# Hashed attention: the four one-hots of a chunk go to TensorE as accumulating operands, and the values run in four column strips

### Which function is being tuned?

```python
def _lsh_attend(qk, v, rotations, bucket_size, n_hashes):      # bucket_size 4, n_hashes 4, head width 16
    bm, t, d = qk.shape                                          # 64 sequences x 8 heads, 128 tokens
    n_buckets = t // bucket_size
    rotated = jnp.einsum('btf,fhi->bhti', qk, rotations)
    rotated = jnp.concatenate([rotated, -rotated], axis=-1)
    buckets = jnp.argmax(rotated, axis=-1)
    ...
    sticker = jnp.argsort(buckets_and_t, axis=-1)
    undo_sort = jnp.argsort(sticker, axis=-1)
    st = sticker % t
    ...
    bk = bqk / norm
    bk = _look_one_back(bk)                                      # a chunk sees itself and the chunk before
    bv = _look_one_back(bv)
    bkv_t = jnp.concatenate([bq_t, jnp.roll(bq_t, 1, axis=1)], axis=2)
    dots = jnp.einsum('bnie,bnje->bnij', bq, bk) * d ** (-0.5)
    self_mask = bq_t[:, :, :, None] == bkv_t[:, :, None, :]
    dots = jnp.where(self_mask, SELF_ATTN_VAL, dots)
    dots_lse = jax.nn.logsumexp(dots, axis=-1, keepdims=True)
    probs = jnp.exp(dots - dots_lse)
    bo = jnp.einsum('bnij,bnje->bnie', probs, bv)
    ...
    w = jnp.exp(logits - jax.nn.logsumexp(logits, axis=1, keepdims=True))
    return jnp.sum(o * w, axis=1)                                # over the 4 hashes
...
h = h + _L1_attn_ref(_layernorm(h, axis=-1), ...)                # the layer around it; Wout and b_out close it
```

### What does the change do?

The two sums on VectorE that made `am` from `hot` are gone, and so is `am`. The four one-hots are kept in a ring of four units. The window product is now four matmuls that accumulate in the same bank, one for each one-hot, and the counts are four accumulating matmuls per head instead of one. The product with the values is split for each head into four matmuls, each with 32 columns of `pT` as weights, that write the four 32-partition strips of the bank.

```diff
--- before.py
+++ after.py
@@ -26,6 +26,7 @@
 HEADS = 8
 DH = P // HEADS
 VOCAB = 44
+STRIPS = [slice(32 * c, 32 * c + 32) for c in range(4)]
 LN_EPS = 1e-5
 
 
@@ -1621,8 +1622,7 @@
         va = q.sb("va", [P, G, HEADS, V])
         places = q.sb("places", [P, CHUNK, G * HEADS], BF16)
         ramp16 = q.sb("ramp16", [P, P], BF16)
-        hot = q.sb("hot", [P, CHUNK, 4, P], BF16)
-        am = q.sb("am", [P, 4, 4, P], BF16)
+        hot = q.sb("hot", [P, 4, CHUNK, 4, P], BF16)
         wm = q.sb("wm", [P, 2, 4, P], BF16)
         absent = q.sb("absent", [P, 2, 4, P], BF16)
         z = q.sb("z", [P, 2, 4, P])
@@ -1720,8 +1720,10 @@
                         eng.wait_ge(am_ready, i * UNITS + u + 1)
                         if u:
                             eng.wait_ge(wm_ready, i * UNITS + u)
-                        t.matmul(s.ps[7][:, :], shift16[:, :], am[:, u % 4, :, :].rearrange("p n t -> p (n t)"),
-                                 start=True, stop=True).then_inc(w_done, 1)
+                        for m in range(CHUNK):
+                            mm = t.matmul(s.ps[7][:, :], shift16[:, :], hot[:, u % 4, m, :, :].rearrange("p n t -> p (n t)"),
+                                          start=m == 0, stop=m == CHUNK - 1)
+                        mm.then_inc(w_done, 1)
 
                     def dots(u):
 
@@ -1746,8 +1748,9 @@
                             keep_busy(nc, s, 5 - u % 2, 3)
                         eng.wait_ge(wm_ready, i * UNITS + u + 1)
                         for n in range(4):
-                            mm = t.matmul(s.ps[5 - u % 2][:, n * P:(n + 1) * P], am[:, u % 4, n, :], wm[:, u % 2, n, :],
-                                          start=True, stop=True)
+                            for m in range(CHUNK):
+                                mm = t.matmul(s.ps[5 - u % 2][:, n * P:(n + 1) * P], hot[:, u % 4, m, n, :], wm[:, u % 2, n, :],
+                                              start=m == 0, stop=m == CHUNK - 1)
                         mm.then_inc(c_done, 1)
 
                     def turn(u):
@@ -1767,7 +1770,9 @@
                         for n, b, tile, k in heads(u):
                             head = 4 * tile + k // 2
                             at = ((b % 2) * HEADS + head) * V
-                            mm = t.matmul(s.ps[6][:, at:at + V], pT[:, u % 2, n, :], va[:, b, head, :], start=True, stop=True)
+                            for strip in STRIPS:
+                                mm = t.matmul(s.ps[6][strip, at:at + V], pT[:, u % 2, n, strip], va[:, b, head, :],
+                                              start=True, stop=True, tile_position=(0, strip.start))
                         mm.then_inc(pv_done, 1)
 
                     window(0)
@@ -1875,15 +1880,13 @@
                     for m in range(CHUNK):
 
                         four = places[:, m, :].rearrange("p (b k) -> p b k", k=HEADS)[:, 2 * two:2 * two + 2, 2 * r:2 * r + 2]
-                        c.done(v.tensor_tensor(hot[:, m, :, :].rearrange("p (o t) n -> p o t n", o=2),
-                                               bc(ramp16[:, :].unsqueeze(1).unsqueeze(1), [P, 2, 2, P]),
-                                               bc(four.unsqueeze(3), [P, 2, 2, P]), ALU.is_equal))
-                    c.settle()
-                    c.done(v.tensor_tensor(hot[:, 0:2, :, :], hot[:, 0:2, :, :], hot[:, 2:4, :, :], ALU.add))
-                    c.settle()
-                    c.tell(v.tensor_tensor(am[:, u % 4, :, :], hot[:, 0, :, :], hot[:, 1, :, :], ALU.add),
-                           am_ready, i * UNITS + u + 1)
-                    c.settle()
+                        ins = v.tensor_tensor(hot[:, u % 4, m, :, :].rearrange("p (o t) n -> p o t n", o=2),
+                                              bc(ramp16[:, :].unsqueeze(1).unsqueeze(1), [P, 2, 2, P]),
+                                              bc(four.unsqueeze(3), [P, 2, 2, P]), ALU.is_equal)
+                        if m < CHUNK - 1:
+                            c.done(ins)
+                        else:
+                            c.tell(ins, am_ready, i * UNITS + u + 1)
 
                 def norms(c, i):
 
@@ -1895,14 +1898,14 @@
 
                 f.dve(eng, 0)
 
-                early = Chain(eng, own_early, 0, 2 + 2 * (CHUNK + 1))
+                early = Chain(eng, own_early, 0, 2 + 2 * (CHUNK - 1))
                 fetch(early, 0)
                 chunks(early, 0, 0)
                 chunks(early, 0, 1)
                 norms(early, 0)
                 early.close()
                 with eng.Fori(0, s.groups) as i:
-                    c = Chain(eng, own, i, 5 + (CHUNK + 1) * UNITS + 3)
+                    c = Chain(eng, own, i, 5 + (CHUNK - 1) * UNITS + 3)
 
                     def finish(two):
```

### Where does the old version spend its time?

The page is one execution under the profiler, slowest core; times in us unless marked ns, Lnnn a source line. Parts: engine busy times, 40 slices in busy tenths (PEclk is TensorE's granted clock), DMA queues, the critical chain, the costliest instruction groups (busy, mean ns, idle before and its releaser), DMA issues. The chain is left out here.

```text
span 8594.6 us, 107373 instructions
## 1 busy us (share of the span) xinstructions
PE 5297.2 (62%) x36392; PEld 4048.2 (47%) x36459; DVE 4716.8 (55%) x11971; ACT 2088.1 (24%) x4914; POOL 1379.9 (16%) x1403
## 2 busy tenths in 40 slices
PE   5777777768322220277777636888875656656585
PEld 3666666656211110145455435566564544445453
DVE  2556665562599999866666634344442333333545
ACT  1333333322000000033333212122123233332221
POOL 0000000016400000011111155111133000000155
PEclk9777777767655555577777668888867555555587
DMA  2000000005200000000000036000034111121144
GB/s 100 0 0 0 0 0 0 0 2 174 74 1 1 1 4 3 1 0 0 0 0 0 0 113 195 6 0 0 0 109 129 45 54 59 46 68 46 30 157 132
DMA packets 228098, 332.80 MB, mean 39 GB/s; under 512 B 33559, under 2 KB 145119, under 8 KB 226143
## 3 DMA queue, kind: packets, MB, share of 16 engines
q1 hardware_dynamic: 165727, 227.49, 8.7%
q0 software_dynamic: 28672, 58.78, 2.3%
q10 hardware_dynamic: 33408, 42.48, 1.4%
HBM read 197.00 MB, written 131.63 MB: 38 GB/s over the span
## 5 line engine op out<-in xcount | busy, mean ns | idle before, releaser
L509 POOL DMA_INDIRECT moe_ygot<-slot_y,moe_slot x448 | 427.3, 954 | 434.7 <-DMA slot_y<-moe_ybuf 231.3
L499 POOL DMA_INDIRECT slot_x<-moe_xn,moe_slot x448 | 433.6, 968 | 236.2 <-issue 135.2
L587 PE MATMUL bank<-moe_xT,moe_wbuf 128*128 128x256 f32 (+1 forms) x1296 | 442.2, 476 | 0.8 <-issue 0.6
L1081 PE MATMUL bank<-nys_yt,nys_um 128*128 128x128 f32 (+1 forms) x3072 | 394.9, 295 | 77.4 <-DVE nys_um L1291 77.4
L1081 PEld LDWEIGHTS bank<-nys_yt,nys_um 128*128 128x128 f32 x3072 | 389.9, 211 | 83.5 <-DVE nys_um L1291 83.5
L595 PEld LDWEIGHTS bank<-moe_wbuf,moe_hid 128*128 128x128 f32 x2960 | 366.4, 192 | 50.4 <-issue 43.1
L595 PE MATMUL bank<-moe_wbuf,moe_hid 128*128 128x128 f32 x2960 | 367.5, 275 | 0.0
L171 PE MATMUL bank<-const_ident 128*128 128x1 bf16 x353 | 65.0, 184 | 452.1 <-DVE lsk_hot L1511 247.4
L1291 DVE SCALAR_TENSOR_TENSOR nys_um<-nys_yt,nys_two 64x256 f32<-64x256 f32 x768 | 322.4, 420 | 38.2 <-ACT nys_yt L1162 17.1
L1878 DVE TENSOR_TENSOR lsa_hot<-lsa_ramp,lsa_places 128x512 bf16<-128x512 bf16 x520 | 325.0, 686 | 2.4
L833 DVE COPY moe_ybuf<-bank 128x256 f32<-128x256 f32 (+1 forms) x232 | 123.1, 531 | 364.1 <-PE bank L595 364.0
(11 more groups left out here) (453 smaller groups left out, 12942.4 us busy)
## 6 DMA issues: line engine op xcount, KB each, us to landing
e_dram<-rel_e_out SPq DMA_DIRECT2D x64, 640.0 KB
rel_e_in<-e_dram SPq DMA_DIRECT2D x256, 128.0 KB
moe_wbuf<-in_moe_pack SPq DMA_DIRECT2D x94, 256.0 KB
moe_wbuf<-in_moe_pack SPq DMA_DIRECT2D x46, 514.0 KB
moe_xbuf<-slot_x SPq DMA_DIRECT2D x92, 256.0 KB
slot_y<-moe_ybuf ACTq DMA_DIRECT2D x92, 256.0 KB
moe_xbuf<-slot_x SPq DMA_DIRECT2D x140, 128.0 KB
slot_y<-moe_ybuf ACTq DMA_DIRECT2D x140, 128.0 KB
```

What stands on the lines that cost most here:

```text
L499: nc.gpsimd.indirect_dma_start(out=s.xs[p][0:BLOCKS[p][1] * B, :], out_offset=bass.IndirectOffsetOnAxis(ap=slot[:, p, t:t + 1], axis=0), i ...
L509: nc.gpsimd.indirect_dma_start(out=ygot[:, n % Y_GOT, :], out_offset=None, in_=s.ys[p][0:BLOCKS[p][1] * B, :], in_offset=bass.IndirectOffs ...
L587: t.matmul(s.ps[LANES[k % len(LANES)]][:, 0:B], wbuf[:, g % W_BUFS, c * P:(c + 1) * P], xT[:, g % 2, 0:B], start=True, stop=True).then_inc ...
L1081: mm = t.matmul(s.ps[1 + b][:, k * 2 * M:k * 2 * M + width * M], um[:, b * K + k, :, :].rearrange("p h m -> p (h m)"), yt[:, b * K + k, 0: ...
```

### How fast was the old version?

| what | value |
|---|---|
| median of 3 runs | 8617.28 us (8598.88 to 8664.02) |
| profiled execution: its time, its span | 8596.47 us, 8594.6 us |
| mean granted TensorE clock over the span | 0.683 |
| TensorE matmul busy, share | 5297.2 us, 62% |
| weight loads busy, share | 4048.2 us, 47% |
| VectorE busy, share | 4716.8 us, 55% |
| ScalarE busy, share | 2088.1 us, 24% |
| GpSimd busy, share | 1379.9 us, 16% |
| one-hots of `lsh_attend`, first and last start | 3588.5 us, 4892.9 us |
| 4000 to 4200 us of the span: TensorE, VectorE, ScalarE, GpSimd busy | 147.79, 131.96, 66.68, 34.37 us |
| the same stretch: granted clock | 0.73 |

### What did the forecast say?

VectorE was taken as the limit by little, with TensorE close behind. Per group 6.2 us more made 99 us, less 49 us from the clock: 8617 + 50 = 8667 us, range 8550 to 8780.

### What happened to the run time?

Change in run time: -0.53%.

The change made the kernel a little faster: 8578.9 us median (8550.57 to 8616.6, 20 runs) against 8626.64 us (8598.88 to 8664.02, 20 runs) beside it, a ratio of 0.9947 (95% interval 0.9932 to 0.9963). The forecast was 8667 us, slower. The profiled executions do not show the difference by themselves: 8594.6 us of span before and 8600.9 us after, since the first lies at the low end of its kernel's runs and the second in the upper half of its own.

| stage, us in the profiled execution | before | after |
|---|---|---|
| hashed attention, first to last start of a one-hot | 1304.4 | 1213.2 |
| mean granted clock in it | 0.74 | 0.86 |
| TensorE matmul busy in it | 967.04 | 949.97 |
| VectorE busy in it | 854.50 | 699.10 |
| relative attention, first to last start on `rel_prob` | 1358.1 | 1407.4 |

The account below looks back on a forecast made before the run.

Parts of the forecast that it names:

- 6.2 us a group net: Hashed-attention loop, per group: 2.3 + 2 x 2.1 + 4 x 0.3 - 1.1 - 0.4 us slower, 99 us in 16 groups.
- the clock gives back 3 us: Mid-group in hashed attention: busier matmuls keep the clock up for a third of 10 us, 49 us in all.
- The step that failed first: Hashed-attention units: VectorE loses about 1.2 us of sums each; only the normalisation unit gives back 1.1 us a group.
- which waits for VectorE's sums: A group's first unit, at half clock: TensorE's +2.1 us was taken as hidden in its wait for VectorE.
- Its own other way: Opposite case: TensorE's additions fit its waits, shorter VectorE chain and steadier clock take 5 us off each group: 8537 us.
- The second step: Product with the values, per full-clock unit: eight passes costing 1.4 us become 32 strip passes costing about 0.6 us.
- the last values: Values product at a group's end: the cheaper strips give back 0.4 us per group.
- The third step: TensorE's extra window and count matmuls double to 3.0 us at half clock, less 0.9 for values: +2.1 us.
- the chain ahead of a group's loop: Window, dots and counts before the loop, serial at half clock: +2.3 us per group.
- two slow units: Half-clock units at a group's start and after the front's normalisation where +2.1 us each is not hidden.
- Nothing else is touched: Outside the hashed-attention loop (some 1,304 us of the span): no change was booked for any other stage.

### Why was the prediction wrong?

The prediction said 8667 us, 50 us slower, with a range of 8550 to 8780 us. The kernel took 8578.9 us against 8626.64 us, so the range held it and the direction was wrong. It went: the two sums that VectorE loses are worth little, because TensorE is nearly as long in each unit; the change costs 6.2 us a group net, and the clock gives back 3 us. That the time lies inside the range is luck: 49 us were lost in a stage that the forecast did not consider, the relative attention, and without them it would be some 8530 us (an estimate, 8578.9 less 49.3), below the range.

**The main cause.** The gain comes from the two sums that VectorE no longer makes, together with the cheaper product with the values, and both are larger than forecast; half of it is lost in another stage. (A stage is the part of the run that one layer takes; the hashed attention has 16 groups of eight units.) In the hashed attention the time fell from 1304.4 to 1213.2 us, 91 us. With the sums left out and TensorE given no more to do than before, which leaves three of the four one-hots out of the computation, that stage took 1219.1 us. With the complete change but the sums kept on VectorE beside it, it took 1339.4 us. With only the product with the values put into strips it took 1246.1 us, with only the one-hots moved to TensorE 1320.7 us. So the sums are worth 85 us, TensorE's additional matmuls cost 102 us, and the strips give 107 us beside them.

**The step that failed first: what VectorE's sums are worth.** They were booked at 1.1 us a group, in the one unit that holds the next group's normalisation, on the ground that in a full-clock unit TensorE waited only 1.34 us for VectorE. That holds for such a unit: its period was 5.76 us before (4277.09 to 4282.85) and 5.74 us after (4249.91 to 4255.65). But a group has few of them. Without the sums and with TensorE as before, a group of eight units fell from 80.84 to 75.56 us, 5.3 us. 1.64 us each were gained between the first write of the group's padded keys (`kpad`) and VectorE's first product of exponentials and counts, and between the first two of these products (13.32 to 11.68 and 7.32 to 5.68 us), 0.85 us in the unit with the normalisation, and 1.3 us behind the last one; the other steps gave and took less than 1 us each. The first product of a group shows why. Timeline before (start us, us, engine, line, operation, idle before):

```profile
4257.63 1.49 PE L165 MATMUL bank<-const_ones,const_ident 128*128 128x512 bf16 x3
...
4260.66 1.14 DVE L1882 TENSOR_TENSOR lsa_hot<-lsa_hot 128x1024 bf16<-128x1024 bf16 x1
4261.83 0.42 DVE L1884 TENSOR_TENSOR lsa_am<-lsa_hot 128x512 bf16<-128x512 bf16 x1
4262.29 0.69 DVE L1952 TENSOR_TENSOR lsa_z<-bank,lsa_z 128x512 f32<-128x512 f32 x1
4263.03 0.42 PEld L1759 LDWEIGHTS bank<-const_ident,lsa_z 128*128 128x128 f32 x4 [2.81 <-DVE lsa_z L1952]
```

VectorE is at the end of the chain here: the large sum took 1.14 us, where its mean is 747 ns, the second sum followed it, the product after them, and TensorE's loads then had waited 2.81 us. The same place after:

```profile
4233.08 0.81 PE L166 MATMUL bank<-const_ones,const_ident 128*128 128x512 bf16 x3
...
4234.02 2.49 DVE L1883 TENSOR_TENSOR lsa_hot<-lsa_ramp,lsa_places 128x512 bf16<-128x512 bf16 x4
...
4236.54 0.69 DVE L1955 TENSOR_TENSOR lsa_z<-bank,lsa_z 128x512 f32<-128x512 f32 x1
4237.29 0.42 PEld L1762 LDWEIGHTS bank<-const_ident,lsa_z 128*128 128x128 f32 x4 [1.92 <-DVE lsa_z L1955]
```

The one-hots end at 4236.5 us and the product follows them at once. From the first write of `kpad` (4248.98 and 4224.57 us) the product started after 13.3 us before and 12.0 us after. The forecast had named this unit as one "which waits for VectorE's sums" and let that hide TensorE's additions; it did not count that the sums' 1.6 us leave the chain as well. Its own other way, 5 us off each group, is what the loop did (5.7 us), and the sums alone gave nearly that with the clock unchanged.

**The second step: the strips.** The forecast took 0.020 us a pass from another stage's strips, 0.6 us for 32 passes, and was near: they took 61.7 us for 4096 passes, 0.015 us each, 0.48 us a unit. What it took too small is the saving in a slow unit, at half clock. It doubled TensorE's additions there and took off 0.9 us for the values, but eight passes had cost 1.89 us at half clock and 32 strip passes cost 0.63 us, a saving of 1.26 us; and it booked 0.4 us for the last values, which gave 1.8 us. Alone, the strips took 3.8 us off a group, 1.8 us of it behind the last product, and with TensorE loaded by the one-hots 6.7 us (81.90 to 75.16 us), in which the clock rose from 0.82 to 0.86 as well. The strips have 128 rows and 32 columns, and the Trainium skill, "TensorEngine Tiling (Array Packing)", section Key Properties, says that different tiles can load weights and multiply in parallel. The trace agrees in that sixteen 32-column matmuls, as 32 passes, took 0.45 us at full clock where four 128-column ones, as 8 passes, took 1.07 us; loads that are merely cheaper with fewer columns would give the same, and no run here tells the two apart.

**The third step: TensorE's additions at half clock.** They were to cost 2.3 us in the chain ahead of a group's loop and 2.1 us in each of two slow units. With the values as before, the additions cost 6.3 us a group (75.56 to 81.90 us), where the forecast had 7.7 us with the values' saving already taken off: 1.5 us ahead of the first product (11.68 to 13.20), 1.7 us and 0.35 us in the two slow units, 2.8 us in the rest. So they were a cost, as forecast, and smaller. In the complete change these places got faster (13.32 to 12.00 us, 7.32 to 6.67 us, 6.40 to 5.95 us), as the two savings above fall in them too.

**The clock.** It did rise, from 0.74 to 0.86 in the stage, more than the forecast had counted on (full speed for a third of the 10 us in mid-group), but the gain does not need it. It rose in each kernel that gave TensorE the one-hots (0.81 to 0.86), two of which were slower in this stage than before, and stayed at 0.74 and 0.75 in the two that did not, both of which were faster. What the higher clock gives back on its own, with the same work on both engines, was not measured, so how much of the strips' 107 us is the clock's stays open.

**The step that was missing: the rest of the kernel.** "Nothing else is touched" was true of the source and wrong for the time. The relative attention went from 1358.1 to 1407.4 us because the change put 624 more TensorE instructions ahead of it. TensorE's pauses there come 128 matmul records, 256 instructions with the loads, apart; where they and the loop's head fall decides how long it pauses. At the head of this loop TensorE stood 2.6 to 3.0 us in each pass but the first before, and 5.5 to 6.4 us after. The kernel before with 56 one-column matmuls (112 instructions, which is 624 modulo 256) ahead of that loop had 1403.9 us there and was 0.64% slower as a whole; the kernel after with eight of them had 1296.7 us there and took 8472.54 us, 1.8% faster than before. What it waited for is seen on the DMA queue that carries instructions. In the kernel before and in the kernel after, the loop brought in nine packets of 16,384 bytes in each pass but the first; the pause at its head spanned one packet in all 15 passes before and two in a row in all 15 after. With the eight matmuls ahead, no packet came in after the first pass, and no pause was left. The Trainium skill, "Runtime: NRT & Kernel Launch", section Instruction fetch mechanics, states that instructions are fetched in blocks of 256, in sequence, and that a taken branch to a block that isn't there waits for its fetch. The trace agrees in the distance of 256 and in the pause at the loop's head, and shows beside it that the same loop can run without any fetch after its first pass, if it lies right. Why it stays loaded at 128 instructions from where it was and not at 112 was not taken apart.

**The sum.** 91 us faster in the hashed attention, 49 us slower in the relative attention, 42 us in all; the medians are 47.7 us apart. The two profiled executions differ by 6.3 us the other way, because two stages in which nothing was changed took longer in the one after: the Nystrom layer 1648.3 us against 1628.8, the retention 833.8 us against 802.9. Over the eight kernels the first took 1623.7 to 1648.3 us and the second 802.9 to 837.1 us. The Nystrom layer runs ahead of the changed code. In the retention the three executions with the change's code ahead of it took 833.8, 812.7 and 823.9 us, and the two with the code as before 802.9 and 820.3 us; these overlap, and whether the change costs something there is not shown.

### What carries over to other kernels?

Where two engines take turns at being the limit, price what is taken from the one and what is given to the other in each kind of unit, the slow first one, the one with extra work and the last one too, and not in the tidy unit in the middle: here the middle unit said 0 us and the group 5.7 us. Measure by stages: here the change to one loop cost 49 us in a loop far behind it by moving its code, and another placement gave 111 us back. When a whole time doesn't fit the stage that was changed, look in other loops for pauses that nothing ends, count the instructions between them, and look at what the instruction queue moved. A few one-off instructions ahead of such a loop, in a stretch that waits anyway, are a cheap test of it, and here they were worth twice as much as the change.

### What did the runs show of the hardware?

- The same loop of TensorE, 16 passes, took 1296.7 to 1407.4 us as its code lay 128 or 112 instructions (modulo 256) from where it was. Over the eight kernels the pause at its head was none, 2.6 to 3.2 us or 5.3 to 6.5 us, and pauses of up to 1.0 us in mid-stream came 256 instructions apart or, after the first pass, not at all.
- The pauses go with packets of 16,384 bytes on the instruction queue: nine in a pass in six of the kernels, none after the first pass in the two without pauses (70 and 71 packets in the whole execution against 203 to 206). A head pause of 2.6 to 3.2 us spans one, one of 5.3 to 6.5 us two. VectorE's program was changed too, and that did not matter: with VectorE's program as after and TensorE's length as before, the relative attention took 1358.4 us, as before (1358.1 us).
- A product of 128 x 32 weights with 17 columns in f32, four strips in turn, took 0.45 us for 32 passes at full clock; with 128 x 128 weights 8 passes took 1.07 us.
- The granted clock of the hashed attention was 0.81 to 0.86 with the one-hots on TensorE and 0.74 or 0.75 without, and was no measure of speed: 0.82 in a stage of 1320.7 us, 0.75 in one of 1219.1 us that did the same work on VectorE.
